# A post-norm attention and expert layer: the turns of the attention output go through V's bank, with work moved to GpSimd

## The diff under test

The three turns in the loop now write psO, V's own bank, in the step in which the products with V would start a new pair; these products come one step later, twice in that step, after ScalarE has copied the turned output into SBUF (turned_sb). VectorE takes the inverses from that copy, and GpSimd multiplies. The double banks of the maxima serve no turns any more. The last turn stays in psM with VectorE, as before. The high parts of the weights are cast by GpSimd in place of ScalarE. The loads of experts 2 and 3 are issued behind the maxima of pairs 1 and 2, one each, where both stood behind pair 2.

```diff
--- before.py
+++ after.py
@@ -122,6 +122,7 @@
 TURN_AT = {(i + 1) * PER_TURN + LAG: i for i in range(TURNS) if (i + 1) * PER_TURN + LAG < TAIL}
 AT_TURN = 38
 AT_PROJECT = 42
+VISITS = [*TURN_AT, AT_TURN]
 
 
 def max_fills():
@@ -129,8 +130,6 @@
     fills = []
     for n in range(-AHEAD, TAIL):
         fills.append(("maxima", n + AHEAD))
-        if n in TURN_AT:
-            fills.append(("turn_out", TURN_AT[n]))
         if n == AT_PROJECT:
             fills.append(("project_out", 0))
     return fills
@@ -214,6 +213,7 @@
         row_max = sb("row_max", [P, 2, GT, SQUARE], F32R)
         turned_max = sb("turned_max", [P, 2, GT * SQUARE])
         oT_sb = sb("oT_sb", [P, QH // 2, P])
+        turned_sb = sb("turned_sb", [P, QH * GT, D + 1])
         inv_sum = sb("inv_sum", [P, QH, GT])
         att_sb = sb("att_sb", [P, GROUPS, GT, E])
 
@@ -287,6 +287,8 @@
         max_turned, shift_in = sem("max_turned"), sem("shift_in")
         row_max_cleared = sem("row_max_cleared")
         scores_ready, exp_done, pv_done = sem("scores_ready"), sem("exp_done"), sem("pv_done")
+        inverted = sem("inverted")
+        turned_copied = sem("turned_copied")
         out_copied, out_turned, normalized = sem("out_copied"), sem("out_turned"), sem("normalized")
 
         att_turned, attT_ready, proj_ready = sem("att_turned"), sem("attT_ready"), sem("proj_ready")
@@ -381,9 +383,8 @@
                 if pg == 1:
                     for t in K_TERMS:
                         lay_k(sp, 1, t)
-                if pg == 2:
-                    for e in range(2, WBUF):
-                        load_expert(e)
+                if 1 <= pg < 1 + WBUF - 2:
+                    load_expert(pg + 1)
                 if pg == 4:
                     sp.dma_start(wout_sb[:, :], w_out).then_inc(weights_in, 16)
                     sp.dma_start(router_sb[:, :], router_t).then_inc(weights_in, 16)
@@ -422,7 +423,9 @@
                 pool.wait_ge(late_read, i + 1)
                 nc.gpsimd.tensor_tensor(parts_of(i, 1), late_x[:, i, :], parts_of(i, 0).bitcast(F32), ALU.subtract).then_inc(part_low, 1)
 
-            def low_weights(e):
+            def split_weights(e):
+                pool.wait_ge(experts_in[e], 2 * 16)
+                nc.gpsimd.tensor_copy(w13_hi[:, e, :], w13_in[:, e % WBUF, :]).then_inc(w_high, 1)
                 pool.wait_ge(w_high, e + 1)
                 nc.gpsimd.tensor_tensor(w13_lo[:, e, :], w13_in[:, e % WBUF, :], w13_hi[:, e, :].bitcast(F32), ALU.subtract).then_inc(w_split, 1)
 
@@ -436,10 +439,21 @@
                 pool.wait_ge(x1T_high, g + 1)
                 nc.gpsimd.tensor_tensor(x1T_lo[:, g, :], x1T_sb[:, :], x1T_hi[:, g, :].bitcast(F32), ALU.subtract).then_inc(x1T_split, 1)
 
+            def scale_heads(i):
+
+                g, part = divmod(i, TURNS // GROUPS)
+                pool.wait_ge(inverted, i + 1)
+                heads = att_sb[:, g, :, part * QH * D:(part + 1) * QH * D].rearrange("p t (h d) -> p h t d", d=D)
+                turned = turned_sb[:, :, :].rearrange("p (h t) c -> p h t c", t=GT)
+                nc.gpsimd.tensor_tensor(heads, turned[:, :, :, 0:D], inv_sum[:, :, :].unsqueeze(3).to_broadcast([P, QH, GT, D]),
+                                        ALU.mult).then_inc(normalized, 1)
+
             for i in range(LATE_PARTS):
                 low_part(i)
             for e in range(NX):
-                low_weights(e)
+                split_weights(e)
+            for i in range(len(TURN_AT)):
+                scale_heads(i)
             root(0)
             low_tokens(0)
             root(1)
@@ -470,7 +484,7 @@
 
                 former = max_fill_before(kind, n)
                 if former is not None:
-                    pe.wait_ge({"maxima": max_done, "turn_out": normalized, "project_out": residual_ready}[former[0]], former[1] + 1)
+                    pe.wait_ge({"maxima": max_done, "project_out": residual_ready}[former[0]], former[1] + 1)
 
             def score_max(m):
 
@@ -509,7 +523,7 @@
                     pe.wait_ge(exp_done, exp_count(TAIL - 1) - (1 if single_of(TAIL - 1, 1) == 0 else 0))
                 elif n < TAIL + BUFFERS:
                     kind, last_fill = MAX_FILLS[(n - TAIL) // 2 - MAX_BUFFERS]
-                    pe.wait_ge({"maxima": max_done, "turn_out": normalized, "project_out": residual_ready}[kind], last_fill + 1)
+                    pe.wait_ge({"maxima": max_done, "project_out": residual_ready}[kind], last_fill + 1)
                 else:
                     pe.wait_ge(exp_done, exp_count(n - BUFFERS))
                 for k in range(KT):
@@ -530,6 +544,8 @@
                     need(pe, out_copied, pg)
                     if n == AT_TURN - LAG:
                         pe.wait_ge(attT_ready, 1)
+                    if n + LAG in TURN_AT:
+                        pe.wait_ge(turned_copied, TURN_AT[n + LAG] + 1)
                 for k in range(KT):
                     for head in range(2):
                         for t in range(GT):
@@ -570,10 +586,8 @@
                 last.then_inc(late_projected, 1)
 
             def turn_out(i):
-                if i < len(TURN_AT):
-                    max_buffer_free("turn_out", i)
-                    target = wide[max_buffer("turn_out", i)]
-                else:
+                target = psO
+                if i >= len(TURN_AT):
                     take_misc(normalized, i + 1)
                     target = psM
                 pe.wait_ge(out_copied, QH // 2 * (i + 1))
@@ -678,19 +692,19 @@
                     project_late(LATE_AT.index(n + AHEAD))
                 if IDLE_FROM <= n < LAG:
                     idle_products(IDLE_STEP, psO[:, 0:G])
-                if n == AT_TURN:
+                if n in TURN_AT:
+                    if TURN_AT[n] == 0:
+                        pe.wait_ge(ident_ready, 1)
+                    turn_out(TURN_AT[n])
+                elif n == AT_TURN:
                     turn_att(0)
                 else:
-                    if n == AT_TURN + 1:
+                    if n - 1 in VISITS:
                         times_v(n - LAG - 1)
                     if n % PER_PAIR == PER_PAIR - 1 and 0 < n < TAIL - 1:
                         pe.wait_ge(shift_in, ((n + 1) // PER_PAIR + 1) * 2 * 16)
                     if n >= LAG:
                         times_v(n - LAG)
-                if n in TURN_AT:
-                    if TURN_AT[n] == 0:
-                        pe.wait_ge(ident_ready, 1)
-                    turn_out(TURN_AT[n])
                 if n == AT_PROJECT:
                     project_out(0)
 
@@ -763,10 +777,6 @@
                     nc.scalar.copy(parts_of(j, 0), late_bank(j)[:, :]).then_inc(part_high, 1)
                     nc.scalar.copy(late_x[:, j, :], late_bank(j)[:, :]).then_inc(late_read, 1)
 
-            def high_weights(e):
-                act.wait_ge(experts_in[e], 2 * 16)
-                nc.scalar.copy(w13_hi[:, e, :], w13_in[:, e % WBUF, :]).then_inc(w_high, 1)
-
             def exponentiate_head(n, head):
                 nc.scalar.activation(probs[:, n % PBUF, head * KT:(head + 1) * KT].rearrange("p h t -> p (h t)"), score_bank(n, head),
                                      ACT.Exp, scale=SCALE).then_inc(exp_done, 1)
@@ -778,6 +788,11 @@
                 act.wait_ge(pv_done, (pg + 1) * PER_PAIR)
                 need(act, out_turned, pg // (QH // 2))
                 nc.scalar.copy(oT_sb[:, pg % (QH // 2), :], psO[:, pg % 2 * P:(pg % 2 + 1) * P]).then_inc(out_copied, 1)
+
+            def copy_turned(i):
+                act.wait_ge(out_turned, i + 1)
+                need(act, normalized, i)
+                nc.scalar.copy(turned_sb[:, :, :], psO[:, :].rearrange("p (b c) -> p b c", c=VCOLS)[:, :, 0:D + 1]).then_inc(turned_copied, 1)
 
             def copy_attT(g):
                 act.wait_ge(att_turned, g + 1)
@@ -824,11 +839,11 @@
                     for t in K_TERMS:
                         if K_PART[t] == 1:
                             lay_k(act, 0, t)
-                if n % 4 == 0 and 0 < n // 4 <= NX:
-                    high_weights(n // 4 - 1)
                 if n == 3:
                     act.wait_ge(ident_ready, 1)
                     nc.scalar.copy(ident_r[:, :], ident[:, :]).then_inc(ident_rounded, 1)
+                if n in TURN_AT:
+                    copy_turned(TURN_AT[n])
                 if n == AT_TURN:
                     copy_attT(0)
                 if n == AT_ROUTE:
@@ -908,11 +923,17 @@
                 step(instruction)
                 settle()
 
+            def invert(i):
+                dve.wait_ge(turned_copied, i + 1)
+                need(dve, normalized, i)
+                nc.vector.reciprocal(inv_sum[:, :, :], turned_sb[:, :, D].rearrange("p (h t) -> p h t", t=GT)).then_inc(inverted, 1)
+
             def normalize(i):
 
                 g, part = divmod(i, TURNS // GROUPS)
```

(7 more changed lines are left out.)

## The program it belongs to

```python
def attention(x, w_qkv, w_out):                    # x (4, 1024, 128), 16 heads of 8
    qkv = jnp.einsum('bse,ef->bsf', x, w_qkv)
    q, k, v = qkv.reshape(b, s, 3, H, D).transpose(2, 0, 3, 1, 4)
    scores = jnp.einsum('bhsd,bhtd->bhst', q, k) / sqrt(D)
    out = jnp.einsum('bhst,bhtd->bhsd', softmax(scores), v)
    return jnp.einsum('bse,ef->bsf', out.transpose(0, 2, 1, 3).reshape(b, s, e), w_out)

def experts(x, router_w, w13, w2):                 # 8 experts, inner size 256, the best 2 count
    probs = softmax(jnp.einsum('bsh,eh->bse', x, router_w))
    weights, indices = jax.lax.top_k(probs, 2)
    weights = weights / (weights.sum(-1, keepdims=True) + 1e-06)
    gate, up = jnp.split(jnp.einsum('bsh,ehi->bsei', x, w13), 2, axis=-1)
    y = jnp.einsum('bsei,eih->bseh', silu(gate) * up, w2)
    return (jnp.take_along_axis(y, indices[..., None], axis=2) * weights[..., None]).sum(axis=2)

x = layernorm(x + attention(x, w_qkv, w_out))
x = layernorm(x + experts(x, router_w, w13, w2))
```

## The kernel as it stood

| What | Value |
|---|---|
| Median of 3 runs | 149.82 us (149.74 to 150.06) |
| Profiled execution: time, and span of its slowest core | 150.03 us, 147.9 us |
| TensorE busy | 132.5 us (90% of the span) |
| VectorE busy | 118.6 us (80%) |
| ScalarE busy | 99.5 us (67%) |
| GpSimd busy | 24.9 us (17%) |
| Mean granted TensorE clock of the eight cores | 0.991 to 0.998 |

### Its profile

How to read it: one execution, slowest core, us unless ns; L and a number is a source line. 1 busy time by engine, 2 the same in 40 slices (tenths; PEclk the granted TensorE clock), 3 DMA queues, 4 the chain that set the end, 5 groups by cost and what they waited for, 6 DMA issues and landing times.

```text
span 147.9 us, 4467 instructions; the slowest of 8 cores (146.8 to 147.9 us)
## 1 busy us (share of the span) xinstructions
PE 132.5 (90%) x1832; PEld 96.1 (65%) x1832; DVE 118.6 (80%) x236; ACT 99.5 (67%) x189; POOL 24.9 (17%) x35
## 2 busy tenths in 40 slices
PE   7978999888889888988899999998999999999970
PEld 5323666445556545565565655676899999999970
DVE  5069989999999999999999999952178685467872
ACT  3345449998998999989889878989543672313500
POOL 7914500320330332130000100010010100001000
PEclk9999999999999999999999999999999999999998
DMA  4561448444262300000000000000000000000101
GB/s 94 148 167 43 107 121 171 120 133 120 36 182 93 107 5 1 4 1 5 0 5 3 4 1 5 0 5 4 0 0 2 4 0 0 0 4 0 35 0 38
DMA packets 6211, 6.54 MB, mean 44 GB/s; under 512 B 1648, under 2 KB 4208, under 8 KB 6192
## 3 DMA queue, kind: packets, MB, share of 16 engines
q1 hardware_dynamic: 5360, 5.74, 14.9%
q10 hardware_dynamic: 832, 0.53, 1.7%
HBM read 4.20 MB, written 0.26 MB: 30 GB/s over the span
## 4 chain that ended last, share of the span: by engine, by line
PE 50%; DVE 24%; ACT 14%; issue 6%; DMA 2%; SPq 0%; DVEq 0%; ACTq 0%
DVE maxima L880 19%; ACT probs L771 11%; PE psO L664 7%; PE psO L537 6%; PE wide L622 6%; PE wide L623 5%; PE wide L624 5%; PE wide L492 4%; PE wide L519 3%; PE psO L454 3%; PE psM L519 2%; PE psM L664 2%; DMA QX<-turned_max 2%; PE psO L460 1%; PE wide L581 1%
## 5 line engine op out<-in xcount | busy, mean ns | idle before, releaser
L880 DVE TENSOR_REDUCE maxima<-wide 128x2 f32<-128x1024 f32 x64 | 74.9, 1209 | 1.7 <-PE wide L492 1.2
L771 ACT ACTIVATE probs<-wide 128x512 f32<-128x512 f32 x74 | 42.8, 602 | 5.9 <-PE psM L519 3.6
L537 PE MATMUL psO<-probs,VX 128*32 128x128 f32 x1024 | 40.2, 278 | 1.1 <-ACT oT_sb L780 0.5
L519 PE MATMUL wide<-QX,KX 32*128 32x256 f32 x180 | 30.9, 323 | 4.2 <-ACT probs L771 2.2
L492 PE MATMUL wide<-KX,QX 32*128 32x512 f32 x128 | 31.7, 496 | 1.5 <-DVE KX L869 1.3
L537 PEld LDWEIGHTS psO<-probs,VX 128*32 128x32 f32 x1024 | 24.4, 109 | 10.9 <-issue 2.5
L519 PEld LDWEIGHTS wide<-QX,KX 32*128 32x128 f32 x180 | 18.6, 183 | 13.9 <-ACT probs L771 12.3
L771 ACT ACTIVATE probs<-psM 128x512 f32<-128x512 f32 x38 | 22.8, 601 | 3.1 <-PE wide L519 2.5
L843 ACT ACTIVATE silu_sb<-wide 128x512 f32<-128x512 f32 x16 | 9.6, 598 | 18.7 <-PE wide L624 18.6
L519 PE MATMUL psM<-QX,KX 32*128 32x256 f32 x76 | 18.9, 328 | 2.5 <-ACT probs L771 1.6
L622 PE MATMUL wide<-x1T_hi,w_hi 128*128 128x256 f32 x64 | 19.7, 308 | 0.0
(11 more groups left out here) (126 smaller groups left out, 131.6 us busy)
## 6 DMA issues: line engine op xcount, KB each, us to landing
w_in<-w SPq DMA_DIRECT2D x8, 256.0 KB, 3.4
w_sb<-w SPq DMA_DIRECT2D x8, 128.0 KB, 3.6
KX<-k_parts SPq DMA_DIRECT2D x3, 256.0 KB, 3.7
xT_sb<-xT SPq DMA_DIRECT2D x2, 256.0 KB, 3.1
QX<-turned_max SPq DMA_DIRECT2D x32, 1.0 KB
KX<-k_parts ACTq DMA_DIRECT2D x3, 128.0 KB, 2.6
QX<-q_parts SPq DMA_DIRECT2D x3, 128.0 KB, 2.7
xres_sb<-xres SPq DMA_DIRECT2D x1, 256.0 KB, 3.5
```

What stands on the lines that cost most here:

```text
L519: last = nc.tensor.matmul(score_bank(n, head)[:, k * G:(k + 1) * G], KX[rows, at, keys], QX[rows, at, g * G:(g + 1) * G], start=True, stop ...
L537: last = nc.tensor.matmul(psO[at:at + VCOLS, pg % 2 * P:(pg % 2 + 1) * P], VX[:, j * KT + k, 2 * pair + head, :], probs[:, n % PBUF, head ...
L771: nc.scalar.activation(probs[:, n % PBUF, head * KT:(head + 1) * KT].rearrange("p h t -> p (h t)"), score_bank(n, head), ACT.Exp, scale=SC ...
L880: nc.vector.tensor_reduce(maxima[:, pg % 2, half, :, tile], wide[max_buffer("maxima", m)][:, :].rearrange("p (h k) -> p h k", h=2), AX_X, ...
```

## On the chip

The kernel now needs 1.6% less time.

The kernel after takes 147.35 us (median of 4 runs, 147.30 to 147.59), the kernel before 149.81 us in the same runs: ratio 0.9842, with an interval of 0.9829 to 0.9855. It is faster by 2.46 us, where 1.0 us was forecast. The profiled execution took 147.30 us, its slowest core spans 145.2 us, and the granted clock of the cores was 0.992 to 1.000.

What follows compares the result with a forecast made beforehand. VectorE was taken to set the pace while the maxima are formed. Product -1.2, bank refill -0.1 and pauses +0.3 gave about -1.0 us: 148.8 us, range 147.9 to 149.8, faster 0.79.

Steps and rivals of the forecast that it cites:

- VectorE bounds the stage of the maxima: While the running maxima are formed, VectorE sets the pace, busy 9.83 of ten us; what it saves should reach the end.
- The product's 0.40 us at each turn: At three turns in the maxima stage, taking the product off VectorE saves 0.40 us each, 1.2 us in all.
- 0.1 us in all for the bank: The turn no longer takes one of the two maxima buffers, worth perhaps 0.1 us of refill.
- "VectorE hides most of" ScalarE's relief: ScalarE loses eight casts, 5.0 us, and gains three copies of 0.3 us; VectorE was said to hide most of this.
- The pause of 0.1 us at each turn: TensorE's pause behind the four transposes may cost 0.1 us each, 0.3 us in all, mostly covered by full maxima buffers.
- its way to a slower kernel: Doubled V products and the copy hold up scores and maxima some 0.6 us at each turn; about 150.4 us, slower 0.11.
- GpSimd has room: GpSimd, which waited 27.3 us for casts, can take eight casts, put at 1.3 us, and three products.
- The other way to a slower kernel: GpSimd's work stretches the maxima by 2%, 1.2 us over 49, giving about 150.4 us; slower 0.11.

## Looking back

### Why the prediction got the direction and missed the size

The change made the kernel faster by 2.46 us (149.81 to 147.35 us) where 1.0 us had been forecast. The main cause is a set of moves that pay only together. The turns leave the double banks of the maxima and their products leave VectorE, so that VectorE reduces maxima straight through a turn. The casts leave ScalarE, so that ScalarE and TensorE can make up the pause of a turn there. A period, the time from the turning of one pair's four maxima to that of the next, fell from 5.71 to 4.98 us where a turn lies in it; 4.98 us is also a quiet period, one without a turn.

The second column gives the median time, the third the sum of the fifteen periods in those cores of the profiled execution that had no late transfer and no fall of the clock:

| Kernel | Time | Fifteen periods |
|---|---|---|
| before | 149.81 to 149.95 us | 79.4 us |
| before, with the turns and products of the kernel after | 149.42 us | 79.0 us |
| before, with the casts on GpSimd | 150.99 us | 79.0 us |
| after, with the turn in a bank of the maxima | 149.44 us | 79.1 us |
| after, with the product on VectorE | 149.77 us | 78.2 us |
| after, with the casts on ScalarE | 149.14 us | 79.0 us |
| after, with the two loads together | 147.64 us | 77.2 us |
| after | 147.35 us | 77.2 us |

The turns alone bring 0.4 us and the casts alone 0.5 us, both together 2.2 us.

- **VectorE bounds the stage of the maxima: right, but not it alone.** It is busy for 9.83 of 10 us before and 9.86 us after. But the loop of ScalarE's exponentials and TensorE's scores was as long within 2%: with the casts on ScalarE a quiet period takes 5.07 us, without them 4.98 us, which is VectorE's own work.
- **The product's 0.40 us at each turn, and 0.1 us in all for the bank: the step that was put together wrongly.** The two were added up from the gap around the product, but they ran in the same time. The trace of the kernel before shows it at the turn near 65 us: the scores for the next maximum were made from 65.78 to 66.28 us, beside the product, and that maximum started at 66.32 us.

```profile
65.78 0.50 PE L492 MATMUL wide<-KX,QX 32*128 32x512 f32 x2
```

With the product moved to GpSimd and the turn left in a bank of the maxima, the period with a turn was 5.67 us against 5.71 us before, VectorE stood idle for 0.60 us in the product's place, and the kernel took 149.44 us, 2.1 us more than the kernel after. So the bank, put at 0.1 us, decided whether the product's move paid at all. With the bank freed and the product left on VectorE, a turn cost 0.4 us more than in the kernel after. Both moves together bring a turn's extra cost from 0.73 us (5.71 - 4.98) to 0.10 us (the inverses, 5.08 - 4.98), 0.6 us each and 1.84 us in all by the two traces, where 1.3 us was forecast, and that only with the casts gone.
- **"VectorE hides most of" ScalarE's relief: wrong, a term put at nothing.** With the eight casts put back on ScalarE and all else as after, the kernel took 149.14 us, 1.79 us more. The quiet periods grow by 0.09 us each. The rest stands behind the first two turns. ScalarE waits 0.68 us for scores behind the doubled products with V and has a cast of 0.62 us to do, right behind the first turn and before the second. TensorE waits for it, and VectorE for TensorE's scores. The periods behind the two turns take 5.65 and 5.43 us in place of 5.08 and 5.09 us, and the one after the second 6.07 us in place of 5.82 us. At the first turn nothing of the gain is left then: the two periods take 10.72 us, and 10.69 us in the kernel before. At the third turn, more than 20 us behind the last cast, all of it is there (10.06 us against 10.66 us before). Which share of the pause each cast carries is not shown.
- **The pause of 0.1 us at each turn: about right as an amount, wrong as a cost.** ScalarE waits 0.60 us at the second turn, where it had waited 0.52 us before, and it has the copy of 0.31 us besides. With the casts gone VectorE never saw it, so the 0.3 us charged for it were not paid. With the casts kept, the first turn cost 0.57 us behind it, near the 0.6 us that the prediction named as its way to a slower kernel; even then the kernel was no slower than before.
- **GpSimd has room: right.** A cast took it 610 ns (estimated: 1.3 us), a product 405 ns, and the maxima stayed at 1203 ns. The other way to a slower kernel that was named, GpSimd's work stretching the maxima, did not come.
- **The loads of the experts were left out of the sum.** With them together again the kernel took 147.64 us, ratio 0.9855 (0.9835 to 0.9875) against 0.9842 (0.9829 to 0.9855) for the kernel after: no difference that the timing resolves. But a wait of 1.12 us of TensorE for a pair's small transfer stands in that trace, one of the four executions took 150.13 us, and over all profiled executions a wait of the products for it was seen only with the loads together (in 6 of 32 cores, and in 0 of 32 with the loads apart).

That the kernel would be faster was foreseen. The gain came out larger than forecast by two effects that the sum put at 0.1 us and at nothing, the bank and the casts.

What stays open: how the kernel before would time with the casts moved and the loads apart. With the loads together its 150.99 us hold one late transfer and the slower clock behind it in the slowest core (7.25 us for one period). From the 0.5 us that its undisturbed cores gained, an estimate is 149.4 us. The combination was not tried.

### What to carry to other kernels

A wait that is hidden behind an engine's own work has no row of its own in the profile: before taking an instruction off a full engine, ask when its next input could be there without it, and which buffer that input must wait for. Where two engines are within 2% of each other, relief on one can be worth little and relief on both more than the sum (here 0.4 us with the turns alone, 0.5 us with the casts alone, 2.2 us with both); so such moves are judged together. Work put into a pause must leave the other engine the slack to make the pause up, and no other task should be due close to it, before or behind.

### What the runs showed of the hardware

- GpSimd and VectorE: a VectorE product with both inputs in SBUF took 1191 ns in place of 291 ns when it met a GpSimd subtraction of two SBUF inputs that had begun 0.24 us earlier, and ended 0.15 us after it. In four other cores it went the same way (1.22 to 1.31 us, the subtraction 0.12 to 0.20 us ahead). In a core where the subtraction began 0.20 us after the product, both took their usual time (0.29 and 1.27 us). The maxima, reductions from PSUM of 1203 ns on average, were not stretched by GpSimd's added work. The Trainium skill, SBUF — State Buffer, section "Who interferes with whom", says that a `tensor_tensor` with both inputs in SBUF contends with GpSimd's reads, and that `tensor_reduce` does not contend on trn2; this case's traces agree on both.
- TensorE's clock: in the slowest cores of two experiments it fell from 2.4 to 1.2 GHz although TensorE never stood still for long: once behind a wait of 1.53 us (busy for 0.52 of the 2 us before), once behind a wait of 0.71 us (busy for 1.29 of the 2 us before). It stayed down for about 3 and 6 us (granted clock 0.53 and 0.51 in those windows), with TensorE busy for 92% and 100% of them. It is not the same every time: of the five cores with the wait of 0.71 to 0.83 us the clock fell in four and stayed up in one (wait of 0.79 us), and in another execution a wait of 1.12 us had no such result. A short wait of a full loop is therefore a risk far beyond its own length: 7.25 us for a period of 4.98 us.
- A cast of 128x512 to fp32r takes 610 ns on GpSimd and 620 ns on ScalarE, while GpSimd's subtraction of two inputs of that size takes 1274 ns.
